# The product of the layer-1 value and output weights, four places further back in TensorE's order

### Which function is being tuned?

```python
def _cma(x1, x2, ...):                       # layer 0, once for ctx and once for fside
    x1n, x2n = _ln(x1, ln1_g, ln1_b), _ln(x2, ln2_g, ln2_b)
    q, k, v = x1n @ Wq + bq, x2n @ Wk + bk, x2n @ Wv + bv
    attn = softmax(einsum('bqe,bke->bqk', q, k) * e ** -0.5)
    return einsum('bqk,bke->bqe', attn, v) @ Wo + bo
output = _cma(x, ctx) + _cma(x, fside) + x   # x (64,128,256), ctx and fside (64,128,128)
x = _ln(output, ln_g, ln_b) @ fc_W + fc_b + output
# layer 1: x attends to ctx
Q, K, V = x @ Wq + bq, ctx @ Wk + bk, ctx @ Wv + bv      # E = 256
out = x + (softmax(Q @ K.T * 256 ** -0.5) @ V) @ Wo + bo
```

### Which lines change?

The call `multiply_W1()` stands four places further back in TensorE's list, behind `turn_x(3)` and ahead of `multiply_W(1)`. The lists of the other engines, the loads, the buffers and the semaphores are as they were.

```diff
             turn_yv(1)
-            multiply_W1()
             values(1)
             scores(1)
             turn_yv(2)
             turn_x(3)
+            multiply_W1()
             multiply_W(1)
             scores(2)
             turn_probs(0)
```

### Where does the old version spend its time?

How to read it: one execution, slowest core, us unless ns; L and a number is a source line. 1 busy time by engine, 2 the same in 40 slices (tenths; PEclk the granted TensorE clock), 3 DMA queues, 4 the chain that set the end, 5 groups by cost and what they waited for, 6 DMA issues and landing times.

```text
span 67.7 us, 1444 instructions; the slowest of 8 cores (66.0 to 67.7 us)
## 1 busy us (share of the span) xinstructions
PE 61.1 (90%) x452; PEld 56.7 (84%) x452; DVE 53.7 (79%) x191; ACT 40.7 (60%) x130; POOL 28.5 (42%) x46
## 2 busy tenths in 40 slices
PE   4989597999996899989999999899999999999930
PEld 4978467999994899969999999899999999897600
DVE  0044889999999678999999999949999697469650
ACT  0743167589999919979599566210534586676200
POOL 5204040731748996799600948993740400000000
PEclk9999999999999999999999999999999999999999
DMA  0697999999988841000000000000000000000754
GB/s 0 207 160 224 308 320 295 324 335 301 235 298 242 335 191 51 0 0 10 0 0 0 0 0 0 0 0 0 0 10 0 5 5 0 0 0 1 281 193 146
DMA packets 3991, 7.57 MB, mean 112 GB/s; under 512 B 400, under 2 KB 1680, under 8 KB 3984
## 3 DMA queue, kind: packets, MB, share of 16 engines
q1 hardware_dynamic: 3552, 6.70, 32.2%
q10 hardware_dynamic: 432, 0.79, 4.1%
HBM read 6.44 MB, written 1.05 MB: 111 GB/s over the span
## 4 chain that ended last, share of the span: by engine, by line
PE 44%; DMA 21%; DVE 14%; SPq 10%; issue 3%; ACT 3%; DVEq 0%
DMA layer_value_w<-in_all 21%; PE bank L652 7%; PE bank L855 5%; PE bank L797 4%; PE bank L645 4%; PE bank L647 4%; PE bank L646 4%; DVE O L1161 3%; PE bank L838 3%; PE bank L784 3%; PE bank L849 3%; PE bank L826 3%; ACT prob L519 2%; DVE yvn L1092 2%; DVE lo L968 2%
## 5 line engine op out<-in xcount | busy, mean ns | idle before, releaser
L1051 DVE BATCH_NORM_STATS2 st<-X 128x6 f32<-128x256 f32 x8 | 3.0, 416 | 4.6 <-DMA X<-in_all 4.6
L308 POOL TENSOR_TENSOR rstd<-wide_var,nhalf 128x4 f32<-128x4 f32 x4 | 4.1, 1034 | 5.5 <-DVE wide_var L1077 5.5
L400 ACT ACTIVATE hi<-bank 128x512 fp32r<-128x512 f32 x6 | 3.6, 596 | 4.3 <-PE bank L751 4.3
L304 POOL TENSOR_TENSOR rstd<-wide_var,nhalf 128x2 f32<-128x2 f32 x4 | 2.8, 704 | 7.1 <-DVE wide_var L1061 7.1
L519 ACT ACTIVATE prob<-bank,nmax 128x128 f32<-128x128 f32 x16 | 5.6, 370 | 0.0
L363 POOL TENSOR_TENSOR X<-O,bias_row 128x512 f32<-128x512 f32 x4 | 5.1, 1281 | 1.1 <-DVE O L1161 1.1
L968 DVE TENSOR_TENSOR lo<-bank,hi 128x512 fp32r<-128x512 f32 x8 | 5.5, 682 | 0.0
L659 PE MATMUL bank<-zeros 128*128 128x128 f32 x24 | 4.5, 361 | 1.0 <-POOL zeros L284 1.0
L323 POOL TENSOR_TENSOR prob<-prob,ri 128x512 f32<-128x512 f32 x3 | 3.1, 1040 | 4.9 <-DVE ri L1152 4.8
L645 PE MATMUL bank<-Fhi,hi 128*128 128x258 f32 x16 | 5.0, 314 | 0.2 <-DVE lo L968 0.2
L400 ACT ACTIVATE x1T<-bank 128x512 f32<-128x512 f32 x4 | 2.4, 598 | 4.5 <-PE bank L826 4.3
(11 more groups left out here) (151 smaller groups left out, 210.7 us busy)
## 6 DMA issues: line engine op xcount, KB each, us to landing
YV<-in_all SPq DMA_DIRECT2D x4, 256.0 KB, 9.6
X<-in_all SPq DMA_DIRECT2D x3, 256.0 KB, 8.8
value_w<-in_all SPq DMA_DIRECT2D x2, 384.0 KB, 10.5
out<-X SPq DMA_DIRECT2D x3, 256.0 KB, 2.2
row<-in_all SPq DMA_DIRECT2D x1, 640.0 KB, 15.3
WqT<-in_all ACTq DMA_DIRECT2D x2, 257.0 KB, 7.3
turned<-in_all SPq DMA_DIRECT2D x1, 512.0 KB, 16.0
Y1T<-in_all SPq DMA_DIRECT2D x1, 512.0 KB, 16.5
```

Source lines behind the costliest of these rows:

```text
L308: pool.tensor_tensor(rstd[g][:, PER:STATS], wide_var[g][:, PER:STATS], nhalf[:], ALU.pow).then_inc(yv_rooted, 1)
L400: act.activation(dst, src, ACT.Copy, scale=scale).then_inc(s, 1)
```

### How long did it take before?

| | before |
|---|---|
| median of 3 runs, us | 70.18 (69.67 to 70.76) |
| profiled execution, its own time, us | 69.91 |
| its span on the slowest core (core 2), us | 67.7 |
| spans of the other seven cores, us | 66.0 to 66.8 |
| TensorE (PE) busy on core 2 | 61.1 us, 90% |
| VectorE (DVE) busy | 53.7 us, 79% |
| ScalarE (ACT) busy | 40.7 us, 60% |
| granted TensorE clock, lowest and highest core | 0.998 and 1.000 |

### What was predicted before the run?

TensorE was taken to set the pace. Slowest core 67.7 to 67.4 us, others 66.7 to about 67.3, so the maximum hardly moves; without a late load, 0.5 us more. Forecast 70.3 us, range 69.6 to 70.9.

### What happened to the run time?

The edit cost 2.0% of the run time.

| | before | changed |
|---|---|---|
| median, us | 69.93 (69.66 to 70.76, 4 runs) | 71.18 (71.08 to 71.51, 4 runs) |
| ratio | 1 | 1.020, 95% interval 1.0148 to 1.0251 |
| profiled execution: slowest core, us | 67.7 | 69.6 |
| the other seven cores, us | 66.0 to 66.8 | 67.4 to 69.5 |

The kernel became slower by 1.25 us, or 1.8 to 2% (the medians give 1.018, the ratio taken over the runs 1.020; its interval lies clear of 1 and on both sides of 1.02). The predicted 70.3 us and its range up to 70.9 are missed.

A forecast was written before the change was run, and what follows sets the result against it.

The forecast's parts named there:

- An ordinary core loses about 0.6 us: TensorE at scores(1), cores without a load wait: idle about 0.65 us, product's 0.86 us behind; net loss about 0.6 us.
- cores without a late load: Kernel time if no core's layer-1 product waits for its weights: claimed to rise by 0.5 us.
- less some slack that the earlier transposes of x 3 give VectorE: After scores(1): earlier x 3 transposes give VectorE slack, taking an unsized part off the loss of about 0.6 us.
- That lost or gained time reaches the end nearly whole: From 29.38 to 43.09 us TensorE is busy 13.67 of 13.71 us, so earlier delays or gains reach the end.
- The maximum hardly moves: Slowest core's span: core 2 falls from 67.7 to 67.4 us, the others rise from 66.7 to about 67.3.
- the one core with the late load: Core 2, 67.7 us: loses 0.83 us before the layer-1 value product, whose weights land only at about 22.15 us.
- gain of 0.3 us: Core 2: scores(1) start near 22.4 instead of 23.5 us; with the product behind, about 0.3 us gained.

### Why was the prediction wrong?

Two calls name the places below: `turn_yv(1)` is TensorE's transposes of ctx and fside for group 1, `turn_yv(3)` those for group 3, about 8 us later. The work's end is the end of VectorE's last addition; only stores follow it.

**The main cause.** The kernel became slower because the product had filled time that TensorE would otherwise have waited, and the change took it out of there. The scores of group 1 cannot start before ScalarE's copy of their turned inputs, which ended 1.5 us after `turn_yv(1)` began in both kernels. The product (0.86 us) and the values (0.45) fitted in just ahead of them. Moved behind them, the product is paid for: the scores of group 2 start 0.86 us later. With the product between the values and the scores of group 1 the kernel took what it took before (ratio 0.9995), and the work's end was where it had been; one place further, behind these scores, the work's end was 0.87 us late. With the product worked out twice, once in the old place and once in the new, TensorE was late by 0.02 us at most behind these scores, beside the changed kernel. A second loss of 0.37 us comes from VectorE, as told below.

**An ordinary core loses about 0.6 us: the idle time was right, the loss too small.** The prediction said that TensorE would stand idle about 0.65 us ahead of the scores of group 1, and that they would start 0.2 us sooner, with the product's 0.86 us behind them, a net 0.6. The idle time was 0.62 us, but these scores started only 0.08 us sooner than before, as TensorE starts some 0.14 us after the copy's end (copy until 22.46, scores at 22.60 on core 0), and they took 0.06 us longer from start to next start after the standstill (0.96 against 0.90 us on core 7). That makes 0.86 us in place of 0.6. (The prediction's own 66.7 to 67.3 us is 0.6; its sentence on cores without a late load says 0.5.)

**The step that failed: "less some slack that the earlier transposes of x 3 give VectorE".** VectorE gave nothing back; it added 0.37 us. On an ordinary core the transposes of x 3 (x of group 3) did not come earlier at all: they began 3.07 us after `turn_yv(1)` on core 0, before it was 3.08. With the scores of group 2 late, VectorE first waited 0.85 us for them, and then normalised fside of group 3 just when GpSimd began a 128x512 multiplication of 1.28 us. The second half of the normalisation ended 0.09 us after that multiplication and took 1.32 us in place of 0.78, and TensorE waited 0.59 us for it instead of 0.22. With GpSimd told to wait until the normalisation was over, both halves took 0.69 us instead of 1.67 and the work's end came 0.75 us sooner. The prediction looked at when VectorE's operands would be ready, and not at what GpSimd would be doing at that time.

**That lost or gained time reaches the end nearly whole: right, up to the work's end.** From `turn_yv(3)` to the last addition it is 36.09 us before and after. So an ordinary core's work ends 0.86 + 0.37 = 1.23 us later.

**"The maximum hardly moves": wrong.** The prediction weighed the one core with the late load (67.7 us against 66.7) as if it set the time, and let its gain of 0.3 us offset the others' loss, which left a rise of 0.1 us. The gain was there at first: on that core, core 2, the scores of group 2 started 5.25 us after `turn_yv(1)` instead of 5.47. The later normalisation took it away again, and its work's end, 44.70 us after `turn_yv(1)` before, came at 44.88. Other cores took its place at the top. In the changed kernel's profile the two slowest, 69.6 and 69.5 us, began `turn_yv(1)` 0.5 us or more later than the median core and needed 3.1 to 3.3 us behind the last addition. Over the executions of the kernel before that stand beside the experiments, the slowest core's median was 67.2 us with 66.7 for a core in the middle; over the four of the changed kernel it was 69.25 with 68.4. In most executions some core is late; a late load is only one of the ways, and removing it does not remove the others.

**What the 1.23 us do not explain.** That 1.23 us of work stand beside 1.25 us between the medians is in part luck. The span of a core in the middle grew by 1.7 us, from 66.7 to 68.4, which is more than its work did. In the profiled executions some 0.3 us of this came ahead of `turn_yv(1)` (20.67 and 20.98 us, median core) and 0.2 us behind the last addition (2.33 and 2.54 us). With the product right behind the scores of group 1, 0.87 us of work went with 1.33 us of time, and with the product worked out twice 1.25 us of work with 1.03 us of time. What sets these parts was not shown.

### What carries over to other kernels?

Before work is moved out of the place between a producer's copy and its consumer on a full engine, count when the consumer can start without it: if the work only fills that time, moving it costs nearly all of its own duration and not the idle time that appears. A change that delays one operation of VectorE by a microsecond can set it beside another GpSimd operation; look up which one runs there. Where all cores run the same program, take the typical core for the sum, and treat one core's late load as one draw among many. Compare the work's end as well as the kernel's time: with the product furthest back, behind `turn_probs(0)`, they moved apart by 1.3 us (0.24 us of work against 1.55 us of time).

### What did the runs show of the hardware?

VectorE's `tensor_scalar` of 128x128 from SBUF to SBUF took 0.33 to 0.34 us when it began with no GpSimd operation running. It took 0.43 to 1.32 us when it began beside a GpSimd `tensor_tensor` of 128x256 or 128x512, and ended 0.08 to 0.09 us behind that one in all 120 cases that the profiles hold (every core of the two kernels and of the six experiments): the wait was for the rest of the other operation, not a share. It took 0.34 us again in the 64 cases in which it ran wholly inside a GpSimd `tensor_tensor` of 128x4 (a power) of about 1.11 us. On core 7 of the kernel before:

```profile
22.22 1.11 POOL L308 TENSOR_TENSOR rstd<-wide_var,nhalf 128x4 f32<-128x4 f32 x1 [0.22 <-DVE wide_var L1077]
22.30 0.34 DVE L1092 TENSOR_SCALAR yvn<-YV,rstd,shift 128x128 f32<-128x128 f32 x1
```

So the length of a GpSimd operation alone does not tell what it will hold up; why this one held up nothing is not shown.

Waits on a semaphore that has long been raised are not free. 48 of them at the head of TensorE's list brought its first matrix instruction from 0.98 to 3.55 us, about 0.05 us for each.

The last two stores were not always quick. Where their issue took 0.84 us, the span ended 2.2 to 2.9 us after the last addition on most cores (3.2 to 4.1 on three where GpSimd waited). Where it took 1.2 to 2.7 us, the span ended 3.1 to 4.2 us after it. A load of code (queue q8, one packet of 0.02 MB) goes with this. On the twelve cores, over three kernels, where that load began between 0.32 us ahead of this issue and 0.25 us behind its start, the issue took 1.68 to 2.70 us. Where it began 1.0 to 1.6 us ahead, as on 36 cores, the issue took 0.83 to 0.97 us on all but three, with 1.18 to 1.36 us. On one core (where GpSimd waited) it began 0.48 us behind the issue's start; there the issue took 0.84 us, and the span still ended 4.06 us after the last addition. The packet itself took longer too: 1.56 to 2.05 us on those twelve cores. The queue's line for half a microsecond in which one such load began on core 7 of the kernel with the product furthest back, behind `turn_probs(0)` (queue, packets, MB, the packet's time as a share of 16 engines' half microsecond, here 1.94 us):

```profile
q8 instruction: 1, 0.02, 24.2%
```

and on core 1 of the same kernel, whose load came at 62.6 us, 1.3 us ahead of an issue of 0.84 us (here 0.92 us):

```profile
q8 instruction: 1, 0.02, 11.5%
```

The Trainium skill's page "Runtime: NRT & Kernel Launch" says in "Instruction fetch mechanics" that an engine's sequencer loads its instructions in blocks of 16 KiB by a DMA queue of its own; the packet's 0.02 MB agrees. In the kernel before, three cores had such a load ahead of the last stores, at 61.8 to 62.5 us; in the changed one seven had, at 63.8 to 64.6 us. That the load makes the stores slow was argued and not shown: it may be the other way round, or both may have one cause. How much of the changed kernel's time comes from it is open.
